# Attention half: when TensorE does the weighted values and the row sums

## What was changed

Within a batch, TensorE no longer does the weighted values of one unit in every unit. In the units that a table names it skips them, and the next unit that is not named catches up, so that two to four units' weighted values follow one another. All named units hold a projection. The table has 4, 4, 4 and 3 units for g = 0 to 3; 13 are in force in the first batch, 15 in each of the six in the middle, 8 in the last. In unit 3 of g = 1 the group also takes the current unit. Row sums stay next to weighted values: for even g in unit 1 (before them) and unit 5 (now after them), for odd g in unit 0 (after them, was unit 1) and unit 6 (before them, was unit 5). No operation is added or removed.

```diff
+    HELD = ((2, 3, 6, 7), (1, 2, 4, 5), (2, 3, 6, 7), (1, 2, 5))
+
+    def holds_values(b, g, u):
+
+        if u not in HELD[g]:
+            return False
+        if isinstance(b, int) and b == 0 and (g, u) in ((0, 6), (0, 7)):
+            return False
+        return not is_last(b) or (g, u) in ((0, 2), (0, 3), (0, 6), (0, 7), (1, 1), (2, 6), (2, 7), (3, 1))
+
+    def odd_sums(g):
+
+        return 1 if g % 2 == 0 else 0
+
+    def even_sums(g):
+
+        return 5 if g % 2 == 0 else 6
+
...
+            done = -1
             for g in range(KV):
...
-                    if u == 1 and (past(b, 1) or g > 0):
+                    if holds_values(b, g, u):
+                        continue
+                    if u == odd_sums(g) and g % 2 == 0 and (past(b, 1) or g > 0):
                         row_sums(2 * s - 1, None)
-                    if u == 5:
-                        row_sums(2 * s, None if is_last(b) and g == KV - 1 else s + 1)
-                    if u > 0:
-                        weighted_values(b, g, u - 1)
-                    elif past(b, 1) or g > 0:
-                        weighted_values(b if g else b - 1, (g - 1) % KV, UNITS - 1)
+                    if u == even_sums(g) and g % 2 == 1:
+                        row_sums(2 * s, s + 1 if nxt or g < KV - 1 else None)
+                    upto = UNITS * g + u - (0 if (g, u) == (1, 3) and nxt else 1)
+                    for n in range(done, upto + 1):
+                        if n >= 0:
+                            weighted_values(b, n // UNITS, n % UNITS)
+                        elif past(b, 1):
+                            weighted_values(b - 1, KV - 1, UNITS - 1)
+                    done = upto + 1
+                    if u == odd_sums(g) and g % 2 == 1:
+                        row_sums(2 * s - 1, None)
+                    if u == even_sums(g) and g % 2 == 0:
+                        row_sums(2 * s, s + 1)
```

## The program it belongs to

```python
q = (x @ Wq).reshape(b, l, H, HD).transpose(0, 2, 1, 3)
k = (x @ Wk).reshape(b, l, KV, HD).transpose(0, 2, 1, 3)
v = (x @ Wv).reshape(b, l, KV, HD).transpose(0, 2, 1, 3)
...
attn = jnp.einsum('bhqd,bhkd->bhqk', q, k) / math.sqrt(HD)
attn = attn + slopes[None, :, None, None] * rel[None, None, :, :]
attn = jax.nn.softmax(attn, axis=-1)
out = jnp.einsum('bhqk,bhkd->bhqd', attn, v)
return out.transpose(0, 2, 1, 3).reshape(b, l, H * HD) @ Wo
```

## Where the time went without the edit

| | before |
|---|---|
| median of 3 executions | 1213.11 us |
| the profiled execution | 1213.06 us, its span 1211.3 us |
| TensorE matmuls busy | 1128.9 us (93%) |
| VectorE, GpSimd, ScalarE busy | 835.5, 747.6, 543.7 us |
| mean granted TensorE clock | 0.981 |
| weighted values, TensorE busy | 274.1 us in 1024 records |
| row sums, TensorE busy | 69.0 us in 256 records |

### One profiled run, no edit

One profiled execution on the slowest core, in us unless ns is written; L12 is line 12 of the kernel. 1 busy time (PEld: TensorE's weight loads), 2 busy tenths in 40 slices (PEclk: granted clock), 3 DMA queues, 4 the chain that ended last, 5 costly groups with the idle time before them and its releaser, 6 DMA issues.

```text
span 1211.3 us, 17869 instructions
## 1 busy us (share of the span) xinstructions
PE 1128.9 (93%) x5472; PEld 709.2 (59%) x5472; DVE 835.5 (69%) x1253; ACT 543.7 (45%) x779; POOL 747.6 (62%) x410
## 2 busy tenths in 40 slices
PE   1989997689999999999999999999999999999997
PEld 0878886445465646564656565656565656565553
DVE  7999983567856686667666866675667566765642
ACT  2544442125444444444454545354535453545444
POOL 5445551136766576758675867586758675867656
PEclk9989999679999999999999999999999999999999
DMA  5331212655435453544354436443645354534410
GB/s 187 133 145 70 105 70 70 137 124 122 101 83 132 110 114 84 132 111 111 81 137 112 110 76 143 109 113 75 143 105 117 75 139 104 117 81 99 101 41 18
DMA packets 86425, 128.37 MB, mean 106 GB/s; under 512 B 27497, under 2 KB 45418, under 8 KB 85870
## 3 DMA queue, kind: packets, MB, share of 16 engines
q1 hardware_dynamic: 86382, 127.85, 43.3%
HBM read 22.43 MB, written 16.78 MB: 32 GB/s over the span
## 4 chain that ended last, share of the span: by engine, by line
PE 69%; DVE 8%; issue 3%; SPq 1%; DMA 1%; POOL 0%; ACT 0%; DVEq 0%; POOLq 0%; ACTq 0%
PE a_bank_o L1196 18%; PE a_bank_s L1182 12%; PE a_bank_s L1183 9%; PE a_bank_m L1157 8%; PE a_bank_f L1093 7%; PE a_bank_f L1122 7%; PE a_bank_d L1207 5%; DVE a_mx L973 2%; PE a_bank_f L1110 2%; DVE a_straight L950 2%; DVE a_straight L941 1%; DVE a_qs L945 1%; DMA a_swapped<-a_qs 1%; DVE a_nml L982 0%; DVE a_bank_d L990 0%
## 5 line engine op out<-in xcount | busy, mean ns | idle before, releaser
L973 DVE TENSOR_REDUCE a_mx<-a_bank_m 128x2 f32<-128x1024 f32 x251 | 306.6, 1222 | 278.3 <-PE a_bank_m L1157 278.2
L892 ACT ACTIVATE a_p<-a_bank_s 128x1024 f32<-128x1024 f32 x256 | 262.4, 1025 | 463.9 <-PE a_bank_s L1183 449.8
L789 POOL TENSOR_TENSOR a_psum<-a_psum,a_p 128x1024 f32<-128x1024 f32 x128 | 307.5, 2402 | 89.7 <-ACT a_p L892 88.8
L785 POOL TENSOR_TENSOR a_psum<-a_p 128x1024 f32<-128x1024 f32 x64 | 157.2, 2456 | 229.0 <-PE a_bank_d L1207 211.0
L1196 PE MATMUL a_bank_o<-a_p,a_v 128*64 128x512 f32 x1024 | 274.1, 613 | 0.1
L1182 PE MATMUL a_bank_s<-a_q,a_k 68*128 68x512 f32 x512 | 230.4, 450 | 3.1 <-DVE a_mx L973 1.6
L1182 PEld LDWEIGHTS a_bank_s<-a_q,a_k 68*128 68x128 f32 x512 | 96.5, 189 | 222.5 <-issue 156.7
L1183 PE MATMUL a_bank_s<-a_q,a_k 128*128 128x512 f32 x512 | 203.9, 398 | 0.0
L1157 PE MATMUL a_bank_m<-a_k,a_q 66*128 66x512 f32 x502 | 164.1, 408 | 11.3 <-DMA a_q<-a_qs 6.9
L1157 PEld LDWEIGHTS a_bank_m<-a_k,a_q 66*128 66x128 f32 x502 | 92.7, 193 | 37.7 <-DVE a_mx L973 9.0
L1196 PEld LDWEIGHTS a_bank_o<-a_p,a_v 128*64 128x64 f32 x1024 | 57.3, 135 | 93.5 <-issue 85.3
(11 more groups left out here) (159 smaller groups left out, 1670.5 us busy)
## 6 DMA issues: line engine op xcount, KB each, us to landing
a_q<-a_qs SPq DMA_DIRECT2D x128, 256.0 KB, 4.4
a_swapped<-a_qs SPq DMA_DIRECT2D x128, 128.0 KB, 2.3
a_q<-a_qs SPq DMA_DIRECT2D x128, 128.0 KB, 2.3
a_k<-a_ks SPq DMA_DIRECT2D x96, 128.0 KB, 3.9
kept_xT<-scratch_xt SPq DMA_DIRECT2D x8, 1024.0 KB, 5.0
x<-in_x SPq DMA_DIRECT2D x8, 512.0 KB, 5.4
scratch_xt<-xTh SPq DMA_DIRECT2D x8, 512.0 KB, 2.8
scratch_xt<-xTl SPq DMA_DIRECT2D x8, 512.0 KB, 3.8
```

What stands on the lines that cost most here:

```text
L785: pool.tensor_tensor(psum[:], p[:, 0], p[:, 1], ALU.add).then_inc(psum_done, 1)
L789: pool.tensor_tensor(psum[:], psum[:], p[:, kt], ALU.add).then_inc(psum_done, 1)
L892: act.activation(p[:, kt], bank_s[:], ACT.Exp).then_inc(exp_done, 1)
L973: dve.tensor_reduce(mx[:, parity, 2 * i:2 * i + 2], bank[:], axis=AX.X, op=ALU.max).then_inc(max_done, 1)
```

## Expected

The prediction took TensorE to bound the attention half. From 1213 us it took 31 for joined pairs and 9 for the negation wait, and added 4 for new waits: 1177 us, range 1164 to 1193.

## Timing with the edit

Change in run time: -2.4%.

| | before | after |
|---|---|---|
| median | 1212.84 us (4 runs, 1212.45 to 1213.34) | 1184.12 us (4 runs, 1182.45 to 1186.23) |
| ratio, 95% interval | | 0.9764 (0.9747 to 0.9781) |
| the profiled execution | 1213.06 us, span 1211.3 us | 1186.23 us, span 1184.4 us |
| TensorE matmuls busy | 1128.9 us | 1097.9 us |
| mean granted TensorE clock | 0.981 | 0.975 |

The account below looks back on a forecast made before the run.

Parts of the forecast that it names:

- TensorE bounds the attention half, so what is saved on its sequence comes off the end: Attention half: TensorE's matmuls are busy 93% of the span and ScalarE waited 449.8 us for scores, so TensorE savings shorten the kernel.
- A joined pair saves about 0.28 us, 111 pairs save 31 us: Weighted values on TensorE: each put-off pair joining a group saves switching between float32r and full float32, about 31 us in all.
- About 9 us back from the wait for the negation: Ahead of the row sums: TensorE idled 12.4 us, 10.9 us for VectorE's negation; other work now between returns about 9 us.
- New waits cost only 4 us: Short units of about 2.8 us: ScalarE's work, later-freed p buffers and later GpSimd additions cost 4 us, given longer catching-up units.
- Slower if ScalarE is late by 0.5 us in each of 111 short units: Units skipping weighted values: late ScalarE gives 55 us back, for about 1228 us; chance of slower 0.04.

## Review

### Why the prediction held, and which term was off

**The main cause.** The kernel became 28.7 us faster (1212.84 to 1184.12 us) because TensorE, which is the bound, goes less often from float32r matmuls to the full float32 pairs of weighted values and back. Each such trip costs about 0.34 us in the timeline, and 111 fewer are made in the program, which makes some 37 us. What shows it: a variant of the change without the stops of TensorE told of below took 1170.30 us; with its pairs put off just the same but parted from each other by maxima matmuls it took 1209.13 us, 38.8 us more for 108 broken joins. With no pair put off and only the row sums moved the kernel took 1205.01 us (1214.06 us before, on that chip).

**TensorE bounds the attention half, so what is saved on its sequence comes off the end.** Right. Its busy time fell by 31.0 us and the span by 26.9 us.

**A joined pair saves about 0.28 us, 111 pairs save 31 us.** Right in kind, too small in size. The trace after gives 1.01, 2.73 and 3.59 us for one, three and four pairs, so a pair in a group costs 0.86 us. The forecast had set 0.91 us, the distance from row sums to weighted values, which still holds part of the cost of the first entry, and a rounded 1.2 us for the lone pair. 111 x 0.33 to 0.34 us is about 37 us, not 31; from the kernel with only the row sums moved to the variant without stops it was 34.7 us.

**About 9 us back from the wait for the negation.** The row sums had waited for VectorE to negate the transposed maxima. Right: TensorE's idle time before the row sums went from 12.4 to 3.4 us, and the row sums' move alone gained 9.05 us.

**New waits cost only 4 us.** This is the term that was most mis-sized (13.8 us), and its place was not named. The forecast looked at ScalarE, at the buffers of exponentials and at GpSimd's additions. The wait came from VectorE: in g = 2 of seven batches TensorE stood about 1.65 us before its maxima, since VectorE's reduction of the maxima before was behind a sum of queries of 2.68 us and one of keys of 1.78 us. In the kernel before these took the same time (2.65 and 1.78 us), but units of 3.99 us gave VectorE room; units of 2.77 us do not. With the second of these sums moved two units later, the kernel took 1170.30 us, 13.8 us less than the changed kernel. Of that 11.0 us are idle time of TensorE before the maxima, which fell from 23.9 to 12.9 us. In two of the batches the granted clock also dipped (0.83 over the 10 us with the stop, so part of it at the lower level of 1.2 GHz), and the group of three pairs behind the stop took 4.21 us in place of 2.73 in one of them; in the other it took 3.91 us and the maxima ahead of it 0.4 us longer. Two such delays of 1.5 to 1.6 us are some 3 us. That the dip follows from the stop was not tested by itself: it stands at the stop, and is absent from 300 to 1100 us in the kernel without stops.

**The sum.** From run to run it is -9.05 us for the row sums (1214.06 to 1205.01), -34.7 for the joins (1205.01 to 1170.30) and +13.8 for the stops and what followed them (1170.30 to 1184.12): -29.9 us, against -28.7 us measured; the 1.2 us between are those between the two measurements of the kernel before. With the timeline's 37 us for the joins it would be -32 us; where those 2 us stay is open. The forecast had -31, -9 and +4. Its errors in the joins and in the waits partly cancel, which is why 1177 us was only 7 us off: that nearness is in part luck. The range of 1164 to 1193 us held.

**Slower if ScalarE is late by 0.5 us in each of 111 short units.** It did not happen: idle time of TensorE before the scores was 2.7 us after, 3.1 us before, and ScalarE still waited 342.1 us for scores.

**What stays open.** Weighted values and row sums differ from the rest in at least two ways: full float32 operands, and output on 64 of the 128 columns of the array. Which of the two makes the cost of the trip was not told apart.

### What to carry to other kernels

Where TensorE is the bound, look at the order of unlike matmuls: the distance from start to start of a lone group and of a double one in the timeline gives the fixed cost of a change, and the number of changes gives the gain. Shortening some units and lengthening others keeps the mean and changes the deadlines: list for each other engine what it must finish within the short units, with the durations that it has in that very stretch, not with its means. The mean of VectorE's sum of queries was 1.12 us before, but in the stretch that mattered it took 2.65 us.

### What the runs showed of the hardware

- VectorE's sums of two SBUF operands, 0.68 us alone, took up to 2.85 us while GpSimd was at its own work, and GpSimd's additions took 2.80 us where 2.40 us is usual and its subtractions 1.75 where 1.28 is. Of the 64 sums of queries in the trace after, the 27 with no GpSimd instruction beside them took 0.68 to 0.69 us. Another 29 started 0.08 to 0.89 us into a GpSimd instruction and ended 0.55 us behind its end, all of them; such a sum lasts what is left of that instruction, and 0.55 us. The other 8 started 0.01 us after GpSimd's and took 0.68 us; there GpSimd's took longer (2.94 us at 665.94 us). Before the change 14 of the 64 were slow. VectorE's product with one operand in PSUM took 0.68 us at 674.86 us, in the middle of GpSimd's addition from 673.22 to 676.02 us. The Trainium skill, GPSIMD Engine Reference, section "Specifications", says that GpSimd's SBUF interfaces are shared with VectorE and that VectorE instructions with two SBUF inputs are among those that contend; the trace agrees, with 2.68 us against 0.68 us. No run here took GpSimd's work away, so this is read from the overlap in the trace.
- Full float32 pairs, here with output on 64 columns, cost 0.86 us each in a row and about 0.34 us more for every group, within 0.01 us from one to four pairs.
- A stop of TensorE of about 1.65 us was followed in two of seven batches by a dip of the granted clock (0.83 over 10 us) that cost another 1.5 to 1.6 us, and in five by none. The wider spread of the changed kernel (1182.45 to 1186.23 us, against 1212.45 to 1213.34 us before) does not show such dips: the kernel without stops ran from 1168.67 to 1172.74 us.
